# Layer 1 with window sums on VectorE, channel sums ahead of column sums, and exp(-ln) with a Newton step

**Profile.** How to read it: one execution, slowest core, us unless ns; L and a number is a source line. 1 busy time by engine, 2 the same in 40 slices (tenths; PEclk the granted TensorE clock), 3 DMA queues, 4 the chain that set the end, 5 groups by cost and what they waited for, 6 DMA issues and landing times.

```text
span 798.2 us, 19210 instructions; the slowest of 8 cores (795.9 to 798.2 us)
## 1 busy us (share of the span) xinstructions
PE 730.6 (92%) x7786; PEld 630.7 (79%) x7786; DVE 698.7 (88%) x1220; ACT 542.3 (68%) x1105; POOL 191.0 (24%) x207
## 2 busy tenths in 40 slices
PE   0299898999999999999999999999989995999995
PEld 0155787888888888888888888888878885999995
DVE  4779799999999999999999999999994644598986
ACT  0243868677787878677777868777676651788884
POOL 2200311122221111112221111111231100356565
PEclk9999899999999999999999999999999997999998
DMA  8900000000000000000000000000000100011111
GB/s 263 280 12 2 1 2 2 1 21 2 22 21 2 21 2 21 2 22 2 21 4 19 21 2 22 1 21 2 21 14 9 41 22 10 26 55 61 60 58 62
DMA packets 18327, 25.06 MB, mean 31 GB/s; under 512 B 3136, under 2 KB 14784, under 8 KB 17856
## 3 DMA queue, kind: packets, MB, share of 16 engines
q1 hardware_dynamic: 18240, 23.84, 9.3%
HBM read 17.54 MB, written 6.29 MB: 30 GB/s over the span
## 4 chain that ended last, share of the span: by engine, by line
issue 44%; PE 30%; POOL 11%; DVE 9%; SPq 3%; ACT 2%; DMA 1%; DVEq 0%; POOLq 0%; ACTq 0%
PE turned L863 6%; POOL a_tri_lo L449 4%; POOL a_tri_hi L449 4%; DVE conv_out L1204 4%; PE ring L873 3%; PE y_sums L873 3%; PE proj L595 3%; PE proj L606 2%; PE proj L545 2%; POOL ln_rs L435 1%; PE proj L854 1%; SPq L382 1%; ACT conv_out L903 1%; PE proj L878 1%; SPq L378 1%
## 5 line engine op out<-in xcount | busy, mean ns | idle before, releaser
L1204 DVE SCALAR_TENSOR_TENSOR conv_out<-conv_in,w_conv,conv_out 128x512 f32<-128x512 f32 x336 | 237.7, 768 | 2.9 <-ACT conv_out L903 2.2
L449 POOL TENSOR_TENSOR a_tri_lo<-a_lo,upto_rel 128x768 fp32r<-128x768 f32 x32 | 47.1, 1473 | 420.0 <-DVE gate L1230 300.6
L606 PE MATMUL proj<-gate,w_out 128*128 128x256 f32 x540 | 121.8, 380 | 0.5 <-DVE xb L1255 0.2
L606 PEld LDWEIGHTS proj<-gate,w_out 128*128 128x128 f32 x540 | 101.1, 190 | 15.1 <-issue 1.6
L903 ACT ACT_TABLE_LOAD x66 | 84.7, 1283 | 2.4 <-PEq L1550 1.3
L903 ACT ACTIVATE gate<-proj 128x512 f32<-128x512 f32 x48 | 28.5, 594 | 66.3 <-PE proj L595 66.3
L903 ACT ACTIVATE y_affine<-turned,chan 128x128 f32<-128x128 f32 x192 | 70.2, 463 | 1.4 <-PE turned L615 1.4
L449 POOL TENSOR_TENSOR a_tri_hi<-a_hi,upto_rel 128x768 fp32r<-128x768 f32 x32 | 47.8, 1495 | 50.0 <-DVE conv_out L1219 47.5
L595 PE MATMUL proj<-xz_hi,w_z_hi 128*128 128x256 f32 x288 | 53.6, 294 | 6.2 <-issue 4.8
L903 ACT ACTIVATE x_d<-conv_out,d_chan 128x128 f32<-128x128 f32 x192 | 59.3, 391 | 0.0
L739 PEld LDWEIGHTS y_sums<-x_dt,mix 64*64 64x64 f32 x1536 | 47.3, 135 | 7.8 <-issue 5.0
(11 more groups left out here) (182 smaller groups left out, 1685.0 us busy)
## 6 DMA issues: line engine op xcount, KB each, us to landing
xb<-in_x SPq DMA_DIRECT2D x8, 768.0 KB, 12.8
out<-gate SPq DMA_DIRECT2D x32, 192.0 KB, 1.9
xres<-in_x SPq DMA_DIRECT2D x15, 384.0 KB, 3.5
gate<-in_w_xbc SPq DMA_DIRECT2D x1, 1152.0 KB, 9.2
conv_out<-in_w_z SPq DMA_DIRECT2D x1, 1152.0 KB, 7.0
w_out<-in_w_out SPq DMA_DIRECT2D x1, 1152.0 KB, 9.6
mix<-in_same_group SPq DMA_DIRECT2D x2, 192.0 KB, 7.6
conv_in<-in_x SPq DMA_DIRECT2D x1, 384.0 KB, 4.4
```

Source lines behind the costliest of these rows:

```text
L449: e.tensor_tensor(out.rearrange("p (h l) -> p h l", h=HEADS), a.unsqueeze(2).to_broadcast([P, HEADS, CK]), upto_rel[:].unsqueeze(1).to_bro ...
L606: mm = e.matmul(proj[1][:, n * HALF:(n + 1) * HALF], w_out[:, k, m * P:(m + 1) * P], gate[:, h, k], start=(k == 0), stop=(k == ZC - 1))
L1204: e.scalar_tensor_tensor(out=acc, in0=conv_in[:, c, dy:ROWS + dy, dx:dx + W], scalar=w_conv[:, c, tap:tap + 1], in1=acc, op0=ALU.mult, op1 ...
```

**Starting point.**

| | before |
|---|---|
| time, median of 3 | 800.56 us (800.25 to 839.85) |
| the profiled execution: time, span of its slowest core | 799.97 us, 798.2 us |
| busy of the span: PE, DVE, ACT, POOL | 92%, 88%, 68%, 24% |
| layer 1 begins (first normalization of VectorE) | 672.75 us |
| PE, DVE, ACT, POOL busy in 700 to 740 us (of 40.00) | 40.00, 36.62, 32.39, 23.27 us |
| granted clock of PE, 0 to 580 us; 660 to 700 us; 700 to 740 us | 0.99; 0.83; 1.00 |
| the three transposes of x of one part, at 697.51 us | 0.49 us |
| last reciprocal ends, last addition of GpSimd ends | 793.44 us, 795.63 us |

**Task.**

```python
# x: (8, 64, 64, 384), float32
x = x + _L0_conv_ref(_gn(x), ...)   # layer 0: projections, 3x3 convolution, chunked scan, norm, gate, projection
x = x + _L1_conv_ref(_gn(x))        # layer 1

def _L1_conv_ref(x):                # windows (1, 5, 20)
    s = box_sum(x, 2, 5)            # sum of 5 columns, zero padded
    num = box_sum(s * s, 3, 20)     # sum of 20 channels
    d = box_sum(box_sum(x * x, 2, 5), 3, 20)
    denum = d * norm                # norm: how many of the 5 columns lie in the image
    return nan_to_num(num / denum, nan=1.0)
```

**Modification.** In layer 1, VectorE normalizes into rows padded with two zeros on each side (GpSimd clears them first) and adds the five columns with three additions. ScalarE squares the normalized values and the sums. TensorE takes the channel sums straight from channels-on-partitions data, which also turns it to positions on partitions; the squares are then copied and go through one matmul of 384 columns for their column sums and the count. The reciprocal of VectorE is replaced by Ln and Exp with scale -1 on ScalarE and one Newton step on VectorE, which also forms the ratio; GpSimd is left with one subtraction. Work is given out one tile ahead, the first tile in two units. In layer 0 the two small activations of each part, whose use was to have a table loaded early, are replaced by table loads written by hand.

```diff
+PADDED = W + WIN_W - 1
+UNITS = [(0, 0, BC_ROWS - 2), (0, BC_ROWS - 2, ROWS)] + [(t, 0, ROWS) for t in range(1, TILES)]
...
+EXP_TABLES, SILU_TABLES, LN_TABLES = "exp_and_others", "silu_and_others", "natural_log_exp_and_others"
...
-L1_CONSTS = ["band_w", "band_wn", "band_c"]
+L1_CONSTS = ["band_wn", "band_c"]
...
-        table_probe = sb("table_probe", P, 2)
...
-        band_w, band_wn = xres_flat[:, 0:P], xres_flat[:, P:2 * P]
...
-        xg = [x_dt[:].rearrange("p u c -> p (u c)").rearrange("p (k n) -> p k n", k=KC),
-              gate_flat[:, SUBS * C:].rearrange("p (k n) -> p k n", k=KC)]
...
-        xg_t, sq_t, s2, qw, x1_pair, rec = (carve(n) for n in range(6))
-        num_den = [carve(7), y[:].rearrange("p (n c) -> p n c", n=2),
-                   mix_flat[:, 0:2 * C].rearrange("p (n c) -> p n c", n=2)]
-        x1_t = [x1_pair[:, 0], x1_pair[:, 1], mix_flat[:, 2 * C:3 * C]]
...
+        padded_at = KC * ROWS * PADDED
+        x_pad = [by_rows(conv_out_flat[:, n * padded_at:(n + 1) * padded_at], PADDED) for n in range(2)]
+        x_pairs = by_rows(conv_out_flat[:, 2 * padded_at:3 * padded_at], PADDED)
+        win = [by_rows(conv_in_flat[:, n * KC * TT:(n + 1) * KC * TT], W) for n in range(2)]
+        sq = [by_rows(v, W) for v in (w_out[:].rearrange("p k c -> p (k c)")[:, 0:KC * TT], x_dt[:].rearrange("p u c -> p (u c)"))]
+        recip, newton, ratio = pair_at(conv_in_flat, 2 * KC * TT), pair_at(gate_flat, SUBS * C), pair_at(gate_flat, (SUBS + 2) * C)
+        x1_t, box_c_sq = pair_at(y[:], 0), pair_at(conv_out_flat, 3 * padded_at)
...
+        l1_num = [turned[:, 0], turned[:, 1], ring[0]]
+        l1_den = [ring[1], y_sums[:, 1], y_sums[:, 0]]
...
+            e.wait_ge(y_summed, START + NSUB)
+            e.memset(conv_out_flat[:, 0:3 * padded_at], 0.0).then_inc(l1_padded, 1)
             root(1)
 
-            def l1_add(q, t, i):
-
-                total = num_den[q % L1_BUFFERS][:, 0]
-                e.wait_ge(l1_reciprocal, q + 1)
-                e.tensor_tensor(total, total, rec[:, i % 2], ALU.mult).then_inc(l1_terms, 1)
-                e.wait_ge(out_stored[i], START + t * 16)
-                e.wait_ge(l1_terms, q + 1)
-                e.tensor_tensor(out_b[:, i], total, x1_t[q % L1_BUFFERS], ALU.add).then_inc(l1_out, 1)
-
-            def l1_slot(t, u, i, stages=3, last=False):
-                if stages > 2:
-                    l1_add(t * SUBS + i - 2, t if i >= 2 else t - 1, (i - 2) % SUBS)
-
-            walk_layer1(l1_slot)
-            end = TILES
-            for i in (SUBS - 2, SUBS - 1):
-                l1_add((end - 1) * SUBS + i, end - 1, i)
+            for t in range(TILES):
+                for i in range(SUBS):
+                    q = t * SUBS + i
+                    e.wait_ge(out_stored[i], START + t * 16)
+                    e.wait_ge(l1_x1_copied, q + 1)
+                    e.wait_ge(l1_ratio, q + 1)
+                    e.tensor_tensor(out_b[:, i], x1_t[q % 2], ratio[q % 2], ALU.subtract).then_inc(l1_out, 1)
...
-            def l1_stage1(q, u, i):
-
-                e.wait_ge(l1_squared, START + q * 2)
+            def den(q):
+
+                e.wait_ge(l1_sq_copied, q + 1)
+                e.matmul(l1_den[q % 3][:, 0:C], band_wn, box_c_sq[q % 2], start=True, stop=True).then_inc(l1_den_boxed, 1)
+
+            def box_c(out, v):
+
                 for k in range(KC):
-                    mm = e.transpose(proj[0][:, k * P:(k + 1) * P], xg[u][:, k, i * P:(i + 1) * P], ident[:])
-                mm.then_inc(l1_transposed, 1)
-
-            def l1_stage2(q, i):
-
-                e.wait_ge(l1_squared, START + q * 2 + 2)
-                e.wait_ge(l1_box_w_read, START + q * 2)
-                for src, band, n in ((xg_t, band_w, 0), (sq_t, band_wn, 1)):
-                    for k in range(KC):
-                        mm = e.matmul(turned[:, n, k * P:(k + 1) * P], src[:, i % 2, k * P:(k + 1) * P], band,
-                                      start=True, stop=True)
-                mm.then_inc(l1_box_w, 1)
-
-            def l1_stage3(q, i):
-
-                e.wait_ge(l1_box_w_read, START + q * 2 + 2)
-                e.wait_ge(l1_sums_copied, START + q - 1)
-                for src, n in ((qw, 1), (s2, 0)):
-                    for k in range(KC):
-                        mm = e.matmul(l1_sums(i)[:, n, BAND_LO[k]:BAND_HI[k]], src[:, i % 2, k * P:(k + 1) * P],
-                                      band_c[:, k, 0:BAND_HI[k] - BAND_LO[k]], start=(k == 0), stop=(k == KC - 1),
-                                      skip_group_check=True)
-                e.wait_ge(l1_sums_copied, START + q)
+                    mm = e.matmul(out[:, BAND_LO[k]:BAND_HI[k]], v(k), band_c[:, k, 0:BAND_HI[k] - BAND_LO[k]],
+                                  start=(k == 0), stop=(k == KC - 1), skip_group_check=True)
+                return mm
+
+            for q in range(NSUB):
+                t, i = q // SUBS, q % SUBS
+                two = slice(i * (BC_ROWS - 2), (i + 1) * (BC_ROWS - 2))
+                unit = t + 1 if t or i else 0
+
+                def of(v, k):
+
+                    return v[t % 2][:, k, two].rearrange("p r w -> p (r w)")
+
+                e.wait_ge(l1_squared, 2 * unit + 2)
+                if q > 2:
+                    e.wait_ge(l1_ratio, q - 2)
+                box_c(l1_den[q % 3], lambda k: of(sq, k)).then_inc(l1_sq_boxed, 1)
+                if q:
+                    den(q - 1)
+                box_c(l1_num[q % 3], lambda k: of(win, k))
+                if q > 1:
+                    e.wait_ge(l1_x1_copied, q - 1)
                 for k in range(KC):
-                    mm = e.transpose(proj[1][:, k * P:(k + 1) * P], xb[:, k, q * P:(q + 1) * P], ident[:])
+                    mm = e.transpose(proj[q % 2][:, k * P:(k + 1) * P], xb[:, k, q * P:(q + 1) * P], ident[:])
                 mm.then_inc(l1_box_c, 1)
-
-            def l1_slot(t, u, i, stages=3, last=False):
-                q = t * SUBS + i
-                if i == 0:
-                    e.wait_ge(l1_x_ready, START + t + 1)
-                l1_stage1(q, u, i)
-                if stages > 1:
-                    l1_stage2(q - 1, (i - 1) % SUBS)
-                if stages > 2:
-                    l1_stage3(q - 2, (i - 2) % SUBS)
-
-            walk_layer1(l1_slot)
-            q = end * SUBS
-            l1_stage2(q - 1, SUBS - 1)
-            l1_stage3(q - 2, SUBS - 2)
-            l1_stage3(q - 1, SUBS - 1)
+            den(NSUB - 1)
...
+            e.preload_act_table_set(EXP_TABLES)
             act(neg_a[:], neg_a[:], ACT.Exp).then_inc(exp_a_ready, 1)
...
+            e.preload_act_table_set(SILU_TABLES)
             silu(0, 0, BC)
...
-                act(table_probe[:, 0:1], minus_half[:, 0:1], ACT.Exp)
+                e.preload_act_table_set(EXP_TABLES)
...
-                act(table_probe[:, 1:2], minus_half[:, 0:1], ACT.Silu)
+                e.preload_act_table_set(SILU_TABLES)
...
-            e.wait_ge(gn_rstd, 2)
+            e.preload_act_table_set(LN_TABLES)
             e.wait_ge(tiny_set, 1)
 
-            def l1_squares(q, i):
-
-                e.wait_ge(l1_transposed, START + q + 1)
-                act(xg_t[:, i % 2], proj[0][:, 0:C], ACT.Copy).then_inc(l1_squared, 1)
-                act(sq_t[:, i % 2], proj[0][:, 0:C], ACT.Square).then_inc(l1_squared, 1)
-
-            def l1_boxes(q, i):
-
-                e.wait_ge(l1_box_w, q + 1)
-                act(s2[:, i % 2], turned[:, 0, 0:C], ACT.Square).then_inc(l1_box_w_read, 1)
-                act(qw[:, i % 2], turned[:, 1, 0:C], ACT.Copy).then_inc(l1_box_w_read, 1)
-
-            def l1_x1(q, i):
-
-                e.wait_ge(l1_box_c, START + q + 1)
-                e.wait_ge(l1_out, START + q + 1 - L1_BUFFERS)
-                act(num_den[q % L1_BUFFERS], l1_sums(i)[:, :, 0:C], ACT.Identity, bias=tiny[:, 0:1])
-                act(x1_t[q % L1_BUFFERS], proj[1][:, 0:C], ACT.Copy).then_inc(l1_sums_copied, 1)
-
-            def l1_slot(t, u, i, stages=3, last=False):
-                q = t * SUBS + i
-                l1_squares(q, i)
-                if stages > 1:
-                    l1_boxes(q - 1, (i - 1) % SUBS)
-                if stages > 2:
-                    l1_x1(q - 2, (i - 2) % SUBS)
-
-            walk_layer1(l1_slot)
-            l1_boxes(end * SUBS - 1, SUBS - 1)
-            for i in (SUBS - 2, SUBS - 1):
-                l1_x1((end - 1) * SUBS + i, i)
+            def squares_x(unit):
+
+                t, lo, hi = UNITS[unit]
+                if t > 1:
+                    e.wait_ge(l1_box_c, (t - 1) * SUBS)
+                e.wait_ge(l1_x_ready, START + unit + 1)
+                act(sq[t % 2][:, :, lo:hi], x_pad[t % 2][:, :, lo:hi, WIN_W // 2:WIN_W // 2 + W], ACT.Square).then_inc(l1_squared, 1)
+
+            def squares_win(unit):
+
+                t, lo, hi = UNITS[unit]
+                e.wait_ge(l1_added, 3 * unit + 3)
```

(199 more changed lines are left out.)

**Effect.** Slower: a run takes 1.0% more time than it did.

The kernel after took 808.61 us (median of 4, 807.96 to 809.26), the kernel before 800.4 us: ratio 1.0104, 95% interval [1.0084, 1.0124]. It is 1% slower, where the prediction had 791 us and a range up to 799 us.

A forecast was written before the change was run, and what follows sets the result against it. Layer 1's limit was to pass from TensorE to VectorE, 114 us from 672.75 to near 787 us; with GpSimd's 1.0 us and the 2.6 us store the span ends near 790.5 us, time near 792, less 1 us for layer 0: 791 us, range 783 to 799.

The forecast's parts named there:

- TensorE stops being the limit, at about 2.6 us a part: Layer 1: without twelve column-sum records and one set of transposes, TensorE needs 2.6 us a part instead of 3.44 us.
- The granted clock stays high: Layer 1: TensorE keeps its clock; otherwise 5.2 us a part, about 845 us; chance of slower by over 2% 0.05.
- idle time of VectorE in the hand-overs: Layer 1: VectorE idling at hand-overs would bring the high end of the range, 799 us.
- VectorE becomes the limit: Layer 1: VectorE replaces TensorE as the limit, at 3.5 us a part against TensorE's 2.6 us.
- Its work taken alone, 3.5 us a part: Layer 1, VectorE: 1.8 us a part of additions and normalization plus 1.7 us of multiply-adds.
- VectorE's sum of 114 us: Layer 1: VectorE at 3.5 us a part takes 114 us in all, from 672.75 us to near 787 us.
- The multiply-adds: Layer 1, VectorE: three of 384 columns a part at 0.56 us, two waiting for the one before, 1.7 us.
- The normalization and the additions: Layer 1, VectorE: three additions at 1.75 us and a normalization of 1.46 to 2.74 us, about 7.3 us a tile.
- The gain of 9 us: Whole kernel, forecast 791 us: VectorE ends near 787 instead of 793.4 us, one GpSimd operation fewer follows, layer 0 gains 1 us.
- One GpSimd operation and the store behind VectorE's last: End of layer 1: one GpSimd operation of about 1.0 us instead of two, then 2.6 us for the store.
- Layer 0 gains 1 us by 64 fewer activations: Layer 0: ScalarE, seldom last there, loses 64 small activations, given 1 us of gain.

**Why the prediction was wrong.**

The main cause: the change moves layer 1's limit from TensorE (3.44 us a part) to VectorE, and VectorE needs more for a part, 3.88 us, than TensorE did. The column sums put three additions of 1.7 us a tile on it, and the three multiply-adds that replace the reciprocal save only 0.6 us a part of its 2.54 us. That VectorE's work is what the time hangs on was shown from both sides: with the two multiply-adds of the Newton step left out, a tile fell from 15.51 to 12.18 us and the kernel to 785 us, where ScalarE and GpSimd took over as the limit; with the reciprocal put back instead, a tile rose to 19.94 us, all of it VectorE's own work, and the kernel to 840.7 us, though ScalarE had less to do. GpSimd's subtraction adds to it: cut to 8 of 384 columns, a tile took 14.15 us and the kernel 799.4 us.

The prediction let VectorE be done after 114 us of layer 1, 32 parts of 3.5 us and little more, and had the kernel at 791 us. Point by point:

- **TensorE stops being the limit, at about 2.6 us a part: right.** It was busy for 53.07 us of 75 us in the middle of layer 1, where a part took 3.88 us. Where nothing else held it, in the last parts of the run with the subtraction cut, it took 2.49 us a part.
- **The granted clock stays high: right where it mattered.** The strongest way to a slower time was a drop to the lower clock in layer 1. The clock was 1.00 from 690 to 792 us. From 673 to 690 us it was 0.55, near the lower of its two levels, where the kernel before had 0.76; VectorE waited for ScalarE twice there, 1.1 us in all up to 691 us. The kernel became slower in another way, which the prediction had only as the high end of its range, idle time of VectorE in the hand-overs.
- **VectorE becomes the limit: right. Its work taken alone, 3.5 us a part: the number is right by luck.** With GpSimd's subtraction cut to 8 columns a part took 3.54 us. But in that run the normalization took 1.46 us a tile and not 2.05, and the additions 5.05 us and not 5.25, while the multiply-adds took 7.49 us and not 6.8, and 0.15 us were idle.
- **VectorE's sum of 114 us: the step that failed.** It added durations of instructions, with no price for one that waits for the one before, for another engine, or for the ends of layer 1. From 673.36 us VectorE went on to 802.29 us, 128.9 us, 14.9 us more. By the terms of the sum:
  - *The multiply-adds,* put at 3 x 0.56 = 1.7 us a part, took 1.95 us, 5.9 us more over the six middle tiles. Most of that has nothing to do with GpSimd: with its subtraction cut they still took 1.87 us. Those that read PSUM take 0.60 to 0.62 us, and one that waits for the one before starts 0.64 to 0.69 us after it.
  - *VectorE's waits,* put at nothing, were 0.53 us a tile, 3.2 us in all: ScalarE's copy of x waits for GpSimd's subtraction of two parts earlier, which reads the same buffer, and so Exp, and with it VectorE, is late. With the subtraction cut, 0.15 us a tile were left.
  - *The normalization and the additions,* put at 7.3 us a tile, took 7.2 us. The value that I had used for the normalization, 2.05 us, lies between its two lengths, and it took 2.06 us: GpSimd's part in it was in the sum.
  - *The two ends of layer 1.* With six middle tiles of 15.51 us taken off, VectorE's 128.9 us leave 35.8 us, where my sum leaves 114 - 6 x 14.1 = 29.4 us, 6.4 us less. Most of that is at the end: the last six parts took 16.3 us, 2.7 us a part and not 1.7, as there is no work of a next tile to fill VectorE. With GpSimd's subtraction cut the two ends still left 34.7 us.
- **What GpSimd's subtraction costs.** It reads SBUF, as do VectorE's additions and its second multiply-add. It stretches the normalization of a tile from 1.46 to 2.06 us and two multiply-adds by 0.16 us each, and it is itself stretched from 1.0 to 2.35 us by the additions. With VectorE's longer waits a tile takes 15.51 us instead of 14.15 us, and the kernel 9 to 10 us more.
- **The gain of 9 us was to come from the two ends, but for 1 us of layer 0.** A part was forecast at 3.5 us against 3.44 us before, so the middle had nothing to give. But the 114 us left 2 us beside the 32 parts, where the kernel before has 120.7 - 110.1 = 10.6 us (672.75 to 793.44 us). The ends did get shorter, by 3.5 us (below).
- **One GpSimd operation and the store behind VectorE's last: about right.** From 802.29 us to the end it was 3.5 us, against 3.6 us forecast.
- **Layer 0 gains 1 us by 64 fewer activations: wrong.** The hand-written table loads alone made the kernel before 1.0013 [1.0003, 1.0023] times as long, 1 us slower.

The last parts, in the timeline of the kernel after:

```profile
792.91 0.62 DVE L1509 SCALAR_TENSOR_TENSOR gate<-y_sums,tiny,conv_in 128x384 f32<-128x384 f32 x1 [0.80 <-ACT conv_in L892]
...
794.25 0.62 DVE L1518 SCALAR_TENSOR_TENSOR gate<-turned,tiny,gate 128x384 f32<-128x384 f32 x1
...
795.04 1.00 POOL L510 TENSOR_TENSOR gate<-y,gate 128x384 f32<-128x384 f32 x1 [1.76 <-DVE gate L1518]
...
796.07 0.49 ACT L892 ACTIVATE y<-proj 128x384 f32<-128x384 f32 x1 [0.86 <-POOL gate L510]
796.45 0.48 ACT L892 ACTIVATE conv_out<-y_sums 128x384 f32<-128x384 f32 x1
...
796.83 0.58 ACT L892 ACTIVATE conv_in<-ring,tiny 128x384 f32<-128x384 f32 x1
...
797.44 0.52 ACT L892 ACTIVATE conv_in<-conv_in 128x384 f32<-128x384 f32 x1
798.00 0.62 DVE L1509 SCALAR_TENSOR_TENSOR gate<-ring,tiny,conv_in 128x384 f32<-128x384 f32 x1 [0.79 <-ACT conv_in L892]
```

This is the circle: VectorE divides, GpSimd subtracts, ScalarE copies x as soon as the buffer is free, then the channel sums of the squares, then come Ln and Exp, and VectorE starts two parts later, 5.09 us after 792.91 us. With a whole tile of work between, the circle is hidden but for 0.53 us. At the end it takes 2.55 us a part. But it is not the only limit there. With the subtraction cut to 8 columns GpSimd's member of the circle fell from 1.00 to 0.20 us, and two parts still took 4.98 us (timeline of that run):

```profile
784.47 0.89 PE L859 MATMUL ring<-xres,x_dt 128*128 128x138 f32 x6
...
784.85 0.62 DVE L1509 SCALAR_TENSOR_TENSOR gate<-y_sums,tiny,conv_in 128x384 f32<-128x384 f32 x1 [1.15 <-ACT conv_in L892]
...
786.96 0.96 PE L859 MATMUL y_sums<-xres,x_dt 128*128 128x138 f32 x6
786.98 0.20 POOL L510 TENSOR_TENSOR gate<-y,gate 128x8 f32<-128x8 f32 x1 [2.91 <-DVE gate L1518]
...
789.83 0.62 DVE L1509 SCALAR_TENSOR_TENSOR gate<-ring,tiny,conv_in 128x384 f32<-128x384 f32 x1 [0.60 <-ACT conv_in L892]
```

There TensorE was busy for all of the 8 us from 782 to 790 us, and went from one part to the next in 2.49 us (784.47 to 786.96 us). In the kernel after it was busy for 5.99 of the 6 us from 790 to 796 us as well. So in the last parts two limits lie side by side, the circle at 2.55 us and TensorE at 2.5 us, and the prediction, which had TensorE at 2.6 us a part, held the number that the end needed.

The sum of the outcome: the six middle tiles cost 6 x (15.51 - 13.76) = 10.5 us more than before, the first and the last tiles of layer 1 together 3.5 us less (132.4 - 93.1 = 39.3 us against 125.5 - 82.6 = 42.9 us), and layer 1 begins 0.6 us later on the slowest core: 7.6 us of span, which is what the spans differ by.

**What to carry to other kernels.**

When work is taken from the limiting engine, add up the new load of the engine that takes it and compare it with the old limit; here 3.5 us a part against 3.44 us left nothing to win in the middle even before the price of running together, and 29% of idle time on TensorE was bought for nothing. Price instructions that wait for each other from start to start: three multiply-adds of 0.56 to 0.62 us took 1.87 us a part with GpSimd out of the way, 0.2 us more than three times 0.56. Look in the old trace for the same instruction with and without GpSimd beside it (2.74 us and 1.46 us for the same three normalizations here). And price the first and the last tile apart: where the next tile's work is missing, the next slowest things set the pace, here TensorE and a circle over three engines, both at about 2.5 us a part.

**What the runs showed of the hardware.**

- A GpSimd subtraction of 8 columns took 1.56 us when a VectorE addition with both inputs in SBUF was running, and ended 0.06 us after it; it took 0.34 us during a normalization, and 0.20 us when VectorE ran neither. At 384 columns it was 2.35 us against 1.0 us.
- The harm went both ways: a VectorE multiply-add with both inputs in SBUF, 0.56 us alone, took 0.72 us when 0.30 us of the subtraction were still to come (at 749.47 us) and 1.02 us when 0.60 us were (at 790.34 us), while those with an input in PSUM stayed at 0.60 to 0.62 us.
- ScalarE's Ln and Exp of 384 columns took 0.58 and 0.52 us, each less than a quarter of VectorE's reciprocal of the same width, 2.54 us.
- TensorE's granted clock was 1.00 in the middle of layer 1 of the kernel after, where TensorE was busy for 53.07 of 75 us, and 0.80 in the run with the reciprocal put back, from 720 to 780 us, where it was busy for 42.36 of 60 us.
